# A four-layer decoder in one program: moving the second half of three attentions' inputs into their loops, and products with the identity in TensorE's waits

**Trace summary.** The page is one execution under the profiler, slowest core; times in us unless marked ns, Lnnn a source line. Parts: engine busy times, 40 slices in busy tenths (PEclk is TensorE's granted clock), DMA queues, the critical chain, the costliest instruction groups (busy, mean ns, idle before and its releaser), DMA issues.

```text
span 1002.1 us, 17365 instructions
## 1 busy us (share of the span) xinstructions
PE 940.9 (94%) x6700; PEld 707.9 (71%) x6700; DVE 607.2 (61%) x1289; ACT 489.9 (49%) x1120; POOL 346.9 (35%) x439
## 2 busy tenths in 40 slices
PE   7999999999898899999999999999999989899999
PEld 4556889985575689994433347777768876678998
DVE  7786743468876652230899986544666467853222
ACT  2564444447635554434766634434435547733443
POOL 4752089955317300000366853222120026410000
PEclk9799999999999999999999999999999999999999
DMA  6700011100010001103000001000000000001011
GB/s 121 218 10 12 1 43 43 33 22 2 2 43 1 12 30 34 43 11 126 0 1 0 1 0 44 1 1 1 1 1 1 1 2 2 4 9 37 28 43 33
DMA packets 32180, 25.49 MB, mean 25 GB/s; under 512 B 3612, under 2 KB 28384, under 8 KB 31843
## 3 DMA queue, kind: packets, MB, share of 16 engines
q1 hardware_dynamic: 32099, 24.39, 8.6%
HBM read 23.85 MB, written 0.52 MB: 24 GB/s over the span
## 4 chain that ended last, share of the span: by engine, by line
PE 67%; DVE 22%; issue 6%; POOL 2%; ACT 2%; POOLq 0%; DVEq 0%; ACTq 0%
PE banks L911 19%; PE banks L888 14%; DVE work L1529 5%; PE banks L368 4%; DVE banks L1522 4%; PE banks L359 3%; PE banks L1741 3%; PE banks L1733 3%; DVE work L533 2%; PE banks L391 2%; PE banks L1755 2%; PE banks L1792 2%; PE banks L1780 2%; PE banks L41 1%; DVE work L525 1%
## 5 line engine op out<-in xcount | busy, mean ns | idle before, releaser
L967 ACT ACTIVATE work<-banks,keep 128x512 f32<-128x512 f32 x236 | 157.0, 688 | 174.0 <-PE banks L888 173.9
L911 PEld LDWEIGHTS banks<-keep,work 128*128 128x128 f32 x1888 | 220.8, 192 | 6.1 <-ACT work L967 0.7
L911 PE MATMUL banks<-keep,work 128*128 128x128 f32 x1888 | 222.7, 275 | 0.6 <-ACT work L967 0.6
L1057 DVE SCALAR_TENSOR_TENSOR keep<-banks,keep 128x128 f32<-128x128 f32 x256 | 72.4, 344 | 177.0 <-PE banks L911 176.3
L888 PE MATMUL banks<-rounded 128*128 128x512 f32 x672 | 172.8, 404 | 3.5 <-DVE rounded L1026 2.0
L888 PEld LDWEIGHTS banks<-rounded 128*128 128x128 f32 x672 | 122.1, 190 | 30.6 <-issue 4.1
L700 ACT ACTIVATE work<-banks,work 128x128 f32<-128x128 f32 (+1 forms) x448 | 121.7, 387 | 36.0 <-DVE work L525 28.6
L150 POOL TENSOR_TENSOR keep<-keep 128x4 f32<-128x4 f32 x26 | 26.7, 1028 | 229.8 <-DVE keep L129 211.7
L1595 POOL TENSOR_TENSOR work<-work,keep 128x1024 f32<-128x1024 f32 x31 | 73.3, 2369 | 62.2 <-DVE work L1529 62.2
L525 DVE TENSOR_REDUCE work<-banks 128x8 f32<-128x1024 f32 (+1 forms) x64 | 68.9, 1077 | 35.5 <-PE banks L359 32.4
L368 PE MATMUL banks<-keep,work 128*128 128x128 f32 (+1 forms) x448 | 64.0, 284 | 10.9 <-DVE work L533 10.7
(11 more groups left out here) (292 smaller groups left out, 1393.0 us busy)
## 6 DMA issues: line engine op xcount, KB each, us to landing
keep<-in_L_ffn_w_dram SPq DMA_DIRECT2D x32, 256.0 KB, 3.1
keep<-in_L_ffn_W_dram SPq DMA_DIRECT2D x16, 256.0 KB, 3.0
keep<-in_L_xattn_Wkv_dram SPq DMA_DIRECT2D x1, 2048.0 KB, 9.0
keep<-in_L_ffn_expert_w_dram SPq DMA_DIRECT2D x8, 128.0 KB, 2.3
keep<-in_L_ffn_expert_w_dram SPq DMA_DIRECT2D x1, 1024.0 KB, 5.6
keep<-in_L_attn_conv_w_dram SPq DMA_DIRECT2D x1, 1024.0 KB, 7.6
keep<-in_ctx_dram SPq DMA_DIRECT2D x1, 960.0 KB, 8.3
keep<-in_x_dram SPq DMA_DIRECT2D x2, 256.0 KB, 3.5
```

Source lines behind the costliest of these rows:

```text
L911: m = pe.matmul(k.ps[:, self.bank(n, j), j * P:(j + 1) * P], k.hT[n % 2][:, c, j * P:(j + 1) * P], w2[c], start=c == 0 and self.kind != "d ...
L967: act.activation(k.hT[n % 2][:, c, :], k.ps[:, c, :], self.func, bias=bias, scale=scale)\
L1057: ins = dve.scalar_tensor_tensor(acc[:, t, :], k.ps[:, self.bank(n, j), j * P:(j + 1) * P], k.w[:, 8 * t + e:8 * t + e + 1], acc[:, t, :], ...
```

**Old kernel.**

- median of 3 timed executions: 1002.85 us (1002.51 to 1004.27)
- profiled execution: 1003.97 us, its span 1002.1 us
- TensorE busy (PE): 940.9 us, 94% of the span
- VectorE (DVE): 607.2 us, 61%
- ScalarE (ACT): 489.9 us, 49%
- GpSimd (POOL): 346.9 us, 35%
- TensorE's granted clock, mean over the span: 0.988 of full speed
- the chain that ended last: PE 67%, DVE 22%, issue 6%, POOL 2%, ACT 2%

**Computes.**

```python
# layer 0: rotary causal attention, 16 heads of 8 channels
x = x + softmax(mask(rope(q) @ rope(k).T)) @ v @ W_O
# layer 0: context patches, summed and spread over the tokens; plus the input map
x = x + depool(ctx) + norm(x) * g_res @ W_in + b_in
# layer 0: top-2 mixture of 8 experts, ReLU
# layer 1: banded self-attention, 16 heads of 8; q = k = v = xn
xn = norm(x); r = xn + softmax(band(xn_h @ xn_h.T)) @ xn_h        # "self"
# layer 1: dense feed-forward, a norm after it
# layer 1: cross-attention on the context, 8 heads of 16, masked keys
x = x + softmax(mask(norm(x)_h @ ctx[:, :, :128]_h.T / 4)) @ ctx[:, :, 128:]_h  # "context"
# layer 1: GELU experts; layer 2: state-space scan, wide cross-attention, 1.58-bit experts
# layer 3: attention with one packed projection of q, k and v, 16 heads of 8
qkv = norm(x) @ W_qkv; x = x + softmax(q_h @ k_h.T / sqrt(8)) @ v_h @ W_out     # "packed"
# layer 3: depool again, then 8 experts with sigmoid gates on the positive logits ("gate")
```

**Patch.** Three parts.

**The loop's order.** In `self`, `context` and `packed` the first steps run on the first half alone. VectorE's maxima of step 0 move out of `vector` to the end of the stage ahead: for `self` and `packed` behind the experts' last sum, before its statistics (the new argument `last`), for `context` between `centre` and `add` of the norm before it. `normal` for the second half moves into the loop (behind the copy of step 1, in `packed` of step 0), the four transposes into step 2 (`packed`: 1), ScalarE's copy of them behind the exponentials of step 3 (`packed`: 2). GpSimd makes the key parts of sequence 1 first and then `power`. In `packed`, `project_half(1)` moves to step 2, takes banks 0, 1 and `MB`, and stands ahead of the scores of step 4, which now wait for its copies. The waits of `spin` on the taps and on the last expert's sum are gone.

**Identity products ahead of the loop.** `self` has 8, `context` 6 and, in step 1, 8 more, `packed` 16; those between the transposes are gone.

**Three other places.** 5 more `spin` ahead of `tensor_counts`; the product with one row of ones becomes one of the 128x128 identity with `b_in` on all partitions; 4 `spin` in the gate experts behind the first `route_logits`.

```diff
@@ class Attention, tensor
         self.scores(pe, 1)
         if self.setup:
+            spin(k, pe, PT0, 5)
             self.setup.tensor_counts(pe)
             spin(k, pe, PT0, 4)
-        if self.kind == "packed":
-            pe.wait_ge(*self.behind.acc_done.upto(self.behind.items))
-        if self.kind == "context":
-            pe.wait_ge(*self.behind.taps_ready.upto(2))
         if self.kind != "rope":
-            spin(k, pe, PT0, 3)
-            self.turn.tensor_half(pe, 1, PT0, 2)
-            spin(k, pe, PT0, {"self": 2, "context": 3, "packed": 5}[self.kind])
+            spin(k, pe, *{"self": (MB, 8), "context": (OB, 6), "packed": (MB, 16)}[self.kind])
+        second = {"rope": None, "packed": 1}.get(self.kind, 2)
         for s in range(self.STEPS + 4):
-            if s + 2 < self.STEPS:
+            projects = self.kind == "packed" and s == 2
+            if s == 1 and self.kind == "context":
+                spin(k, pe, OB, 8)
+            if projects:
+                self.project_half(pe, 1)
+            elif s + 2 < self.STEPS:
                 self.scores(pe, s + 2)
             if s < self.STEPS:
                 self.turn_weights(pe, s)
...
-            if s == 0 and self.kind == "packed":
-                self.project_half(pe, 1)
             if 1 <= s <= self.STEPS:
                 self.times_v(pe, s - 1)
+            if projects:
+                self.scores(pe, s + 2)
+            if s == second:
+                self.turn.tensor_half(pe, 1)
@@ project_half: banks 0, 1, MB for the second half; waits for the weights of step 2
+        q_bank, k_bank, v_bank = (0, 1, MB) if h else (2, 3, OB)
         pe.wait_ge(*self.turn.xT_ready.upto(h + 1))
...
         if h:
-            pe.wait_ge(*self.v_ready.upto(1))
+            pe.wait_ge(*self.p_ready.upto(3))
@@ scores
+        if s == 4 and self.kind == "packed":
+            pe.wait_ge(*self.q_ready.upto(2))
+            pe.wait_ge(*self.turned_qk.upto(4))
@@ vector
-        self.maxima(dve, 0)
+        if self.kind == "rope":
+            self.maxima(dve, 0)
...
-        if self.kind != "rope":
-            self.norm.normal(dve, 1)
         self.maxima(dve, 1)
...
+            if s == {"rope": None, "packed": 0}.get(self.kind, 1):
+                self.norm.normal(dve, 1)
@@ pool
-        if self.kind != "rope":
-            self.norm.power(pool, 1)
         self.values_of(pool, 0)
...
             self.key_blocks(pool, 1)
+            self.norm.power(pool, 1)
@@ scalar
-        self.weights(act, 0)
-        if self.kind != "rope":
-            self.turn.scalar_half(act, 1)
-        self.weights(act, 1)
...
+            if s == {"rope": None, "packed": 2}.get(self.kind, 3):
+                self.turn.scalar_half(act, 1)
@@ Experts.tensor, behind route_logits(pe, 0)
+                if self.kind == "gate":
+                    spin(k, pe, PT0 + 1, 4)
@@ Experts.vector, for the second half, ahead of token_stats
+                if h and last is not None:
+                    last(dve)
@@ Depool.tensor_pooled
-            pe.matmul(k.ps[:, self.banks[h], :], k.ones[0:1, :], bcast(k.wide["b_in0"][0:1], 1, 4), start=True, stop=True)
+            pe.matmul(k.ps[:, self.banks[h], :], k.ident, bcast(k.wide["b_in0"], 1, 4), start=True, stop=True)
@@ VectorE's list
                 l1_after.centre(dve, h)
+                if h:
+                    l1_cross.maxima(dve, 0)
                 l1_after.add(dve, h, n6)
...
-            l0_ffn.vector(dve, n3, done=beside_relu)
+            l0_ffn.vector(dve, n3, done=beside_relu, last=lambda dve: l1_attn.maxima(dve, 0))
```

More of the change, by code:

```diff
@@ L324, in project_half @@
         at = slice(h * HALF, (h + 1) * HALF)
+        q_bank, k_bank, v_bank = (0, 1, MB) if h else (2, 3, OB)
         pe.wait_ge(*self.turn.xT_ready.upto(h + 1))
[L326 removed]
         if h:
[L328 removed]
+            pe.wait_ge(*self.p_ready.upto(3))
+        for w, bank in zip(k.l3_qk, (q_bank, k_bank)):
+            pe.matmul(k.ps[:, bank, :], w, k.xnT[:, at], start=True, stop=True).then_inc(self.qk_done.sem, 1)
         for b in range(4 * h, 4 * h + 4):
[L330 removed]
+            m = pe.matmul(k.ps[:, v_bank, b % 4 * P:(b % 4 + 1) * P], k.xnT[:, b * P:(b + 1) * P], k.l3_wv,
                           start=True, stop=True)
         m.then_inc(self.vp_done.sem, 1)
[L333 to L335 removed]
     def scores(self, pe, s):
@@ L379, in times_v @@
             elif self.proj:
-                pe.wait_ge(*self.v_ready.upto(2))
+                pe.wait_ge(*self.v_ready.upto(2 if self.kind == "rope" else 1))
                 if self.setup:
@@ L403, in back @@
                 pe.wait_ge(*self.turned_qk.upto(4))
+                pe.wait_ge(*self.v_ready.upto(2))
             if self.setup:
@@ L456, in vector @@
         for s in range(self.STEPS + (5 if self.kind == "packed" else late)):
-            if s + 2 < self.STEPS:
+            projects = self.kind == "packed" and s == 2
+            if projects:
+                self.keys_half(dve, 1)
+            elif s + 2 < self.STEPS:
                 self.maxima(dve, s + 2)
-            if s == 1 and self.kind == "packed":
-                self.keys_half(dve, 1)
             if s % 2 == 0 and 4 <= s <= self.STEPS + 2:
@@ L468, in vector @@
                 self.turned_weights(dve, s)
+            if projects:
+                self.maxima(dve, s + 2)
+            if s == {"rope": None, "packed": 0}.get(self.kind, 1):
+                self.norm.normal(dve, 1)
             if s == 0 and self.setup:
@@ L488, in keys_half @@
         dve.wait_ge(*self.qk_done.upto(2 * h + 2))
-        dve.tensor_copy(k.k_all[:, h * HALF:(h + 1) * HALF], k.ps[:, MB if h else 3, :]).then_inc(self.turned_qk.sem, 2)
+        dve.tensor_copy(k.k_all[:, h * HALF:(h + 1) * HALF], k.ps[:, 1 if h else 3, :]).then_inc(self.turned_qk.sem, 2)
     def keys(self, dve, h):
@@ L660, in scalar @@
             self.setup.scalar_rows(act)
-        self.weights(act, 0)
-        if self.kind != "rope":
-            self.turn.scalar_half(act, 1)
-        self.weights(act, 1)
-        if self.kind == "packed":
-            self.queries(act, 1)
-            self.values(act, 1)
+        for s in range(2):
+            self.weights(act, s)
         for s in range(2, self.STEPS + 4):
@@ L670, in scalar @@
                 self.weights(act, s)
+            if s == {"rope": None, "packed": 2}.get(self.kind, 3):
+                self.turn.scalar_half(act, 1)
+            if s == 3 and self.kind == "packed":
+                self.queries(act, 1)
+                self.values(act, 1)
             if s % 2:
@@ L680, in values @@
         k = self.k
-        bank = OB if self.kind == "packed" else 2 + h
+        bank = (OB, MB)[h] if self.kind == "packed" else 2 + h
         act.wait_ge(*self.vp_done.upto(h + 1))
@@ L688, in queries @@
         act.wait_ge(*self.qk_done.upto(2 * h + 1))
-        act.activation(k.q_all[:, h * HALF:(h + 1) * HALF], k.ps[:, MB if h else 2, :], ACT.Copy, scale=Q_SCALE)\
+        act.activation(k.q_all[:, h * HALF:(h + 1) * HALF], k.ps[:, 0 if h else 2, :], ACT.Copy, scale=Q_SCALE)\
             .then_inc(self.q_ready.sem, 1)
@@ L987, in split_x, with vector @@
         self.split(dve, self.k.dchain, self.k.xnT, self.x_high, self.x_low, h * HALF).then_inc(self.x_split.sem, 1)
-    def vector(self, dve, after=None, done=None):
+    def vector(self, dve, after=None, done=None, last=None):
         k, c = self.k, self.k.dchain
@@ L2518, in decoder @@
         l2_mamba = Mamba(k, n8, t8)
-        l1_cross.behind = l2_mamba
         n9 = Norm(k)
@@ L2799, in _ @@
             l2_ffn.vector_start(dve, split_first=False)
-            l2_ffn.vector(dve, n12, done=lambda dve, n: l3_attn.first_parts(dve) if n == 15 else None)
+            l2_ffn.vector(dve, n12, done=lambda dve, n: l3_attn.first_parts(dve) if n == 15 else None,
+                          last=lambda dve: l3_attn.maxima(dve, 0))
             l3_attn.vector(dve, n13, tail=depool_sums)
```

**Estimate beforehand.** TensorE (94% busy) was taken as the bound, with four half-clock stretches of about 23.6 us; gains 4.6 + 1.2 + 1.6 + 1.2 + 3.1 + 0.9 = 12.6 off 1003.97 gave 991.4 us, range 988.5 to 994.

**After the run.** Change in run time: -0.95%.

The changed kernel takes 993.09 us (median of 20 executions, 990.02 to 1005.06) against 1002.83 for the kernel before (20 executions beside it): ratio 0.9905, 95% interval 0.9887 to 0.9922.

The account below looks back on a forecast made before the run.

Parts of the forecast that it names:

- no window at 0.50 behind the start: Sign of a right forecast: after the kernel's start, no stretch with TensorE at half clock; mean granted clock near 1.00.
- Rope: Rope attention: five identity products ahead of the count keep TensorE's clock up; gain 4.6 us, bounds 0 and 5.2.
- Depool: Depool step: a bias product with 128 rows instead of one keeps the clock up; gain 1.2 us, bounds 0 and 1.5.
- gate: Gate experts: four products fill the wait behind the logits, twelve products then run faster; gain 1.6 us, bounds 0 and 1.6.
- Self: Self loop's start: scores of step 2 come 2.15 us earlier, part given back; net 1.2 us, bounds -0.7 and 2.15.
- Context: Context loop's start: earlier scores of steps 2 and 4; net gain 3.1 us, 1.4 of it clock; bounds 1.4 and 4.3.
- Packed: Packed loop's start: step 2 3.3 us earlier, step 4's scores 0.6 late; net gain 0.9 us, bounds -0.6 and 2.2.
- Rival A: A slow clock stretch stays or comes anew: 996.0 us if rope's stays, 992.9 for a new short one; chance 0.17.
- Rival B: In the three loops `normal` takes 2.30 us each, uncovered, and sets VectorE's pace: 3.6 us more, 995.0; chance 0.10.
- Rival C: Identity products do not hold the clock; all four slow stretches stay: 1000.2 us; chance 0.07.
- Rival D: In three loops the second half's copy comes too late, delaying step 8's scores: slower, 1011.6 us; chance 0.04.

**Why the prediction was right, and where not.**

The time (991.4, measured 993.09) was in the range and the direction right, but the sign named for it, no window at 0.50 behind the start, did not come. In spans: the old order with a full clock takes 992.9, the new one 988.3, so the order brings 4.6. The falls took 1002.1 - 992.9 = 9.2 us in the profiled execution of before and 991.2 - 988.3 = 2.9 in that of after, so the clock brings 6.3. Together 10.9. Predicted were 3.8 for the order (self 1.2, context 3.1 - 1.4, packed 0.9) and 8.8 for the clock. So the order brought 0.8 more and the clock 2.5 less than summed; that these partly cancel is luck.

- **Rope, 4.6.** Right: 4.7 at the scores of step 6, 4.9 at the end of the stage, and GpSimd's key parts are what is late next, as named (releaser L639).
- **Depool, 1.2, and gate, 1.6.** Right in size: `normal` at 98.20 is 6.35 earlier than at 104.55, rope's 4.9 and 1.4 of its own; the gate's twelve products take 1.6 less. That this is the doing of the four products is not shown: without them the gate ran at the full clock in all three profiles of the loops alone.
- **Self, 1.2.** 1.95 at step 2 (predicted 2.15), 1.46 left at step 5.
- **Context, 3.1.** 6.0 at step 2 (predicted 6.1), 3.4 at step 4 (4.3), 2.9 at step 5. The scores of step 4 are released by GpSimd's key parts, as named. Then the tail's fall took 1.5 back, which no step had priced.
- **Packed, 0.9.** Step 2 came 3.5 earlier (predicted 3.3); the scores of step 4 were not 0.6 late but 0.1 and were left behind quickly: 1.35 at step 6. The fall at 829.8 took this back, so that about 0.1 was left in this execution.
- **Rival A**, a slow stretch that stays or comes anew, had 0.17. Here the prediction was weakest: I asked of the four places seen whether their falls would stay, and gave a new one, for 1.5, little weight and no place. The profiles of one program show that a fall is drawn anew in each execution, also where the last profile had none. 17 of 20 executions of the changed kernel have at least one, so the likeliest case was my sum less one or two falls: 991.4 + 1.4 or 2.8, near the median; the rival's 992.9 for one new fall is nearer to it than my 991.4. That the number of falls had been four in the profile of before was also one draw.
- **Rival B.** `normal` in the loops took 1.52, 1.47 and 2.01 (817.51 in packed), not 2.30, and no row names it as a releaser of the scores. The condition that GpSimd always has key parts to make did not hold in self: they end at 220.75 (218.71 + 2.04), 0.66 us into the `normal` that starts at 220.09. The Trainium skill's exclusive lock (SBUF — State Buffer, "SBUF: two separate sides") is not refuted by this, since the four passes of one `normal` need not all meet GpSimd; as a price for the whole group 2.30 was too high.
- **Rival C**, that products do not hold the clock, is refuted by the three places together (one of eight executions at 0.991 or less, against 57 of 68), and more by the loops without their start products. There I had priced too little: the products at the loops' starts were for me 1.4 us of clock in context, and are worth 1015.56 - 993.09 = 22.5. The new order without them made the kernel slower than before.
- **Rival D.** Slower executions did come, by another mechanism: not the second half's copy, but long stretches at the low clock. Two of 20 executions of the changed kernel are long (1005, about 12 us over the median). That the stretch lies in the context's loop, as in the kernel without start products, is not shown, since no profile caught one; for it speak the counts by kernel and that none came in 17 executions with products in the loop's waits.

**What to carry to other kernels.**

Where TensorE's clock falls, a profile shows one draw: compare executions by span and mean granted clock, separate the time at a full clock from the price of the falls, and price a fall in every quiet place of the changed order, not only where the last profile had one. Before a loop of narrow products, make sure that it starts at the full clock, since at the low one it becomes the bound itself and may stay there to its end, as it did here in one profile of two. Products that fit into a wait cost nothing measurable here; with one in each wait of the loop no long execution came in eleven. And before a gain is put down to products in a place, profile the program without them more than once: the gate ran at the full clock without them, too.

**What was not expected of the hardware.**

A TensorE 96% busy in a loop of mostly narrow products stayed at the low clock for 51.1 us, while in another profile the same loop was back after 3.2 us. A wait of 1.66 us left the clock at full in two of three profiles of one program, and a wait of 1.57 us at full in the kernel before and at half in the changed one. In the changed kernel each short fall cost about 1.4 us.
